# Late keys projected in sixteen pieces of 256 columns, and a reordered beginning

## The diff under test

The late keys are projected as sixteen matmuls of 256 columns, in every second step of pairs 0 and 1, in place of eight of 512 columns in four steps of each. The two steps of pair 0 that take a second maximum unit move from 2 and 6 to 3 and 7. In the beginning, the signs come with the weights `wk0` in one DMA; the query weights of pair 0 are loaded on SP's queue behind the first block of the context; VectorE copies the transposed x out of PSUM in place of ScalarE; the second block of pair 0's keys is projected after the queries; only one key block is projected ahead of the first maximum unit; the warm-up of TensorE runs on another tile and starts as soon as that tile is set. Between the beginning and the pairs, two waits for the last value copies are replaced by one wait per score bank, and the copies that clear the rows of `q_stack` move into the loop of units.

```diff
-LEAD, TURN_STEP, MORE_UNITS = 5, STEPS - 3, (2, 6)
-KEY_STEPS, KEY_PAIRS = (3, 7, 10, 14), (0, 1)
+LEAD, TURN_STEP, MORE_UNITS = 5, STEPS - 3, (3, 7)
+KEY_STEPS, KEY_PAIRS = (0, 2, 4, 6, 8, 10, 12, 14), (0, 1)
...
-            return range(2 * un + 2, 2 * un + 4) if un < 3 else range(0)
+            return range(2 * un + 1, min(2 * un + 3, NPC))
...
-            if at >= 0:
+            if at < 0:
+                engine.wait_ge(s("v_done"), VB - LATE_V + at + 3)
+            else:
...
-            sp.dma_start(w_k0, a["wk0"]).then_inc(s("wk0_in"), 16)
-            for n in range(2):
-                load_context(n)
+            sp.dma_start(w_ks, a["wk0"]).then_inc(s("wk0_in"), 16)
+            load_context(0)
+            sp.dma_start(w_qs, a["wq0"].rearrange("(c p) n -> p c n", p=P)).then_inc(s("w0_in"), 16)
+            load_context(1)
...
-                pool.wait_ge(s("k1_raw"), 2 * c + 2)
+                pool.wait_ge(s("k1_raw"), (c + 1) * (CK // L))
...
-            act.dma_start(signs, a["signs"]).then_inc(s("w0_in"), 16)
-            act.dma_start(w_qs, a["wq0"].rearrange("(c p) n -> p c n", p=P)).then_inc(s("w0_in"), 16)
...
-                act.activation(k_raw1[:, i * PK:(i + 1) * PK], ps[:, score_bank("k", i), :], ACT.Copy
+                act.activation(k_raw1[:, i * L:(i + 1) * L], ps[:, score_bank("k", i), 0:L], ACT.Copy
...
-            act.wait_ge(s("w0_in"), 16 * 2)
+            act.wait_ge(s("wk0_in"), 16)
             stack_high(0)
-            xnT_copy(0, 2)
-            stack_high(1)
             act.wait_ge(s("q_ready"), 1)
             act.activation(q_stack[:, 0, :], ps[:, 1, 0:L], ACT.Copy, scale=signs[:, 3:4]).then_inc(s("q_hi_ready"), 1)
-            for i in range(2):
-                k_high(i)
+            stack_high(1)
+            k_high(0)
...
+            def warm_up(n, bank):
+
+                filled = v_all[:, 0:P // H, :, DH:VW].rearrange("p k h o -> p (k h o)")
+                pe.wait_ge(s("tiles_set"), 1)
+                for _ in range(n):
+                    mm(ps[:, bank, 0:P], filled, filled)
...
-                mm(ps[:, score_bank("k", i), :], w_kv[:, P:2 * P], ct_raw[:, i * PK:(i + 1) * PK]).then_inc(s("k_ready"), 1)
+                mm(ps[:, score_bank("k", i), 0:L], w_kv[:, P:2 * P], ct_raw[:, i * L:(i + 1) * L]).then_inc(s("k_ready"), 1)
...
+            warm_up(12, 7)
             pe.wait_ge(s("ident_ready"), 1)
-            keep_busy(10, 7)
             pe.wait_ge(s("wk0_in"), 16)
             project_pair0(0)
-            transpose_xn(0, 2, between=lambda: project_pair0(1))
-            pe.wait_ge(s("w0_in"), 16 * 2)
+            transpose_xn(0, 2, between=lambda: keep_busy(2, 7))
+            pe.wait_ge(s("w0_in"), 16)
             for c in range(KF):
                 ins = mm(ps[:, 1, 0:L], w_qs[:, c, :], xnT[:, c, :], c == 0, c == KF - 1)
             ins.then_inc(s("q_ready"), 1)
+            project_pair0(1)
             pe.wait_ge(s("wk_in"), 16)
-            for i in range(2):
-                project_k(i)
+            project_k(0)
...
-            pe.wait_ge(s("v_done"), VB - LATE_V)
             max_turn(0)
             for v in range(VB - LATE_V, VB):
                 project_v(v)
-            pe.wait_ge(s("v_done"), VB)
...
+            for h in range(QT):
+                dve.wait_ge(s("ln_tr"), h + 1)
+                dve.tensor_copy(xnT[:, :, h * P:(h + 1) * P], ps[:, 2 + h, 0:D].rearrange("p (c t) -> p c t", c=KF)
+                                ).then_inc(s("xnT_ready"), 1)
```

More of the change, by code:

```diff
@@ L141, in perceiver @@
         ones_r = place("ones_r", S // DH, dt=F32R, rows=DH)
-        w_k0, w_qs, signs = place("w_k0", P), place("w_qs", KF, P), place("signs", 5)
+        w_ks, w_qs = place("w_ks", P + 5), place("w_qs", KF, P)
+        w_k0, signs = w_ks[:, 0:P], w_ks[:, P:]
         cursor[0] = o_raw_at
@@ L684, in _ @@
                         act.dma_start(rows_of.rearrange("(c g) q -> g c q", c=KF), f32(part)).then_inc(s("q_out"), 16)
+                if un in (Q_UNIT + 4, Q_UNIT + 5):
+                    r = HP * (un - Q_UNIT - 4) + ONE_ROW
+                    act.activation(q_stack[r:r + 1, 1:, :], v_all[r:r + 1, 0, 0:1, DH:VW].to_broadcast([1, NP - 1, L]), ACT.Copy,
+                                   scale=0.0).then_inc(s("tiles_set"), 1)
                 if un == Q_UNIT + 6:
@@ L1415, in _ @@
             layernorm(0, X)
-            dve.wait_ge(s("w0_in"), 16 * 2)
-            for i in range(AHEAD):
-                stack_low(i)
+            for h in range(QT):
+                dve.wait_ge(s("ln_tr"), h + 1)
+                dve.tensor_copy(xnT[:, :, h * P:(h + 1) * P], ps[:, 2 + h, 0:D].rearrange("p (c t) -> p c t", c=KF)
+                                ).then_inc(s("xnT_ready"), 1)
+            dve.wait_ge(s("wk0_in"), 16)
+            stack_low(0)
             dve.wait_ge(s("q_hi_ready"), 1)
@@ L1421, in _ @@
                                      ).then_inc(s("q_lo_ready"), 1)
-            for i in range(2):
-                k_low(i)
+            stack_low(1)
+            k_low(0)
             for un in range(UNITS):
@@ L1433, in _ @@
             max_unit(1, 0)
-            dve.wait_ge(s("v_done"), VB)
+            dve.wait_ge(s("v_done"), VB - LATE_V - 1)
             dve.memset(ps[:, PV_BANK, 0:L], 1.0).then_inc(s("tiles_set"), 1)
@@ L1720 @@
         "wqT": get("L0_xattn_Wq").T, "wkvT": get("L0_xattn_Wkv").T, "woT": get("L0_xattn_Wo").T,
-        "wk0": stacked(get("L0_xattn_Wkv").T[:, 0:RP], (0, DH, ONE_ROW + 1)),
+        "wk0": np.concatenate([stacked(get("L0_xattn_Wkv").T[:, 0:RP], (0, DH, ONE_ROW + 1)), stack_signs()], axis=1),
         "wq0": stacked(get("L0_xattn_Wq").T[:, 0:RP], (0, DH, ONE_ROW + 1)),
-        "signs": stack_signs(),
         "wv1": get("L1_xattn_Wv"),
```

## The computation

```python
x = x + _L0_xattn_ref(_layernorm(x), ctx_512, Wq, Wkv, Wo)

def _L0_xattn_ref(x, z, Wq, Wkv, Wo):        # x: (2, 256, 256), z: (2, 4096, 128)
    Q = (x @ Wq.T).reshape(B, xN, NUM_HEADS, HEAD_DIM)
    KV = (z @ Wkv.T).reshape(B, zN, 2, NUM_HEADS, HEAD_DIM)
    K = KV[:, :, 0]
    V = KV[:, :, 1]
    attn = jnp.einsum('bqhd,bkhd->bhqk', Q, K) * SCALE
    attn = jax.nn.softmax(attn, axis=-1)
    O = jnp.einsum('bhqk,bkhd->bqhd', attn, V).reshape(B, xN, DIM)
    return O @ Wo.T
```

## Where the time went without the edit

| | value |
|---|---|
| median of 3 runs (range) | 400.28 us (399.79 to 401.4) |
| the profiled execution, its time | 398.58 us |
| its span on the slowest core (all cores) | 396.6 us (394.0 to 396.6) |
| PE busy | 378.2 us, 95% |
| DVE busy | 283.6 us, 72% |
| ACT busy | 215.8 us, 54% |
| POOL busy | 89.9 us, 23% |
| chain of waits | PE 74%, issue 8%, DVE 8%, ACT 4%, DMA 2% |
| granted PE clock, 50 to 60 us | 0.66 of full |
| granted PE clock, 10 us slices 60 to 110 us | 1.00 |

### Its profile

One profiled execution on the slowest core, in us unless ns is written; L12 is line 12 of the kernel. 1 busy time (PEld: TensorE's weight loads), 2 busy tenths in 40 slices (PEclk: granted clock), 3 DMA queues, 4 the chain that ended last, 5 costly groups with the idle time before them and its releaser, 6 DMA issues.

```text
span 396.6 us, 7590 instructions; the slowest of 8 cores (394.0 to 396.6 us)
## 1 busy us (share of the span) xinstructions
PE 378.2 (95%) x2944; PEld 236.2 (60%) x2944; DVE 283.6 (72%) x400; ACT 215.8 (54%) x403; POOL 89.9 (23%) x123
## 2 busy tenths in 40 slices
PE   6999899999999999999999989989998999999996
PEld 5365544545555555555443766448888989883553
DVE  2778679787899999999702579986688875823331
ACT  4644557878889899999898441111205318112210
POOL 2721213435559100000000017751000006100000
PEclk9999969999999999999999998999999999999999
DMA  7559942564554798891000799003900000191000
GB/s 166 159 100 214 247 117 69 158 187 152 119 145 106 200 253 214 202 225 44 2 0 2 221 325 342 15 0 116 307 3 2 0 2 0 55 321 51 0 2 7
DMA packets 16834, 48.05 MB, mean 121 GB/s; under 512 B 3584, under 2 KB 8832, under 8 KB 15648
## 3 DMA queue, kind: packets, MB, share of 16 engines
q1 hardware_dynamic: 12608, 39.34, 36.8%
q0 software_dynamic: 1952, 6.37, 4.6%
q10 hardware_dynamic: 2240, 1.87, 1.8%
HBM read 37.66 MB, written 7.16 MB: 113 GB/s over the span
## 4 chain that ended last, share of the span: by engine, by line
PE 74%; issue 8%; DVE 8%; ACT 4%; DMA 2%; POOL 1%; ACTq 0%; POOLq 0%; DVEq 0%
PE ps L825 73%; DVE h_st L1479 3%; DVE ps L1473 3%; DMA w_qs<-in_wq 2%; ACT probs L710 2%; PE ps L1311 1%; DVE mxp L1396 1%; ACT probs L714 1%; POOL rstd L508 1%; DVE stats L1365 1%; ACT xnT L625 0%; PE ps L841 0%; ACT v_all L654 0%; POOL qm_lo L610 0%; DVE xn L1374 0%
## 5 line engine op out<-in xcount | busy, mean ns | idle before, releaser
L1396 DVE TENSOR_REDUCE mxp<-ps 128x2 f32<-128x1024 f32 x128 | 155.6, 1225 | 17.5 <-PE ps L825 16.3
L714 ACT ACTIVATE probs<-ps 128x512 f32<-128x512 f32 x224 | 120.2, 599 | 14.0 <-PE ps L825 5.0
L825 PEld LDWEIGHTS ps<-q_stack,k_stack 49*128 49x128 f32 x512 | 61.2, 188 | 56.2 <-ACT probs L714 40.1
L825 PE MATMUL ps<-q_stack,k_stack 49*128 49x256 f32 x512 | 92.4, 312 | 1.5 <-ACT probs L714 0.8
L825 PE MATMUL ps<-k_stack,q_stack 49*128 49x512 f32 x256 | 91.1, 463 | 0.3 <-DVE mxp L1396 0.3
L825 PE MATMUL ps<-probs,v_all 128*17 128x256 f32 x1024 | 81.4, 390 | 0.9 <-ACT o_raw L718 0.6
L825 PEld LDWEIGHTS ps<-k_stack,q_stack 49*128 49x128 f32 x256 | 44.3, 187 | 9.3 <-issue 7.7
L508 POOL TENSOR_TENSOR rstd<-mv,minus_half 128x2 f32<-128x2 f32 x6 | 4.4, 731 | 154.9 <-DVE mv L1368 154.9
L825 PEld LDWEIGHTS ps<-probs,v_all 128*17 128x17 f32 x1024 | 17.0, 95 | 19.3 <-ACT probs L710 1.3
L598 POOL TENSOR_TENSOR hc<-h_st,c_bc 128x256 f32<-128x256 f32 x31 | 21.9, 725 | 17.2 <-DVE h_st L1479 12.4
L825 PE MATMUL ps<-hc,ident 128*128 128x256 f32 x64 | 21.6, 443 | 1.6 <-POOL hc L598 1.0
(11 more groups left out here) (278 smaller groups left out, 567.2 us busy)
## 6 DMA issues: line engine op xcount, KB each, us to landing
w<-in_w SPq DMA_DIRECT2D x8, 2048.0 KB, 15.8
k_stack<-k_parts SPq DMA_DIRECT2D x48, 128.0 KB, 3.5
k_stack<-k_parts SPq DMA_DIRECT2D x48, 64.0 KB, 3.7
ct_raw<-in_ctxT SPq DMA_DIRECT2D x8, 256.0 KB, 8.2
k_parts<-k_hi POOLq DMA_DIRECT2D x4, 512.0 KB, 4.1
k_parts<-k_lo POOLq DMA_DIRECT2D x4, 512.0 KB, 5.1
w_all<-in_packed SPq DMA_DIRECT2D x2, 1006.0 KB, 7.6
k_stack<-k_hi SPq DMA_DIRECT2D x28, 64.0 KB, 3.1
```

Of the source, the lines that this page charges most:

```text
L714: act.activation(probs[:, g % PRING, :], ps[:, score_bank(p, st, j), :], ACT.Exp, scale=SCALE).then_inc(s("p_ready"), 1)
L825: return pe.matmul(out, lhsT, rhs, start=start, stop=stop, skip_group_check=True)
L1396: dve.tensor_reduce(mxp[:, p % 2, :, qt, c:c + 1], ps[:, bank:bank + 2, :], AX.X, ALU.max).then_inc(s("mx_used"), 1)
```

## Measured

Slower: a run takes 1.2% more time than it did.

The changed kernel takes 407.25 us in the median of four executions (404.49 to 410.94); the kernel before, timed with it, 400.84 us. The ratio is 1.0123, 95% interval 1.0085 to 1.0162: about 5 us slower.

A forecast was written before the change was run, and what follows sets the result against it. TensorE was taken to bound the kernel where the change acts. Terms of +1.6, -0.6 and -0.4 us gave +0.6; a possible clock gain pulled the likeliest total to about the old time: 400.2 us, between 397.6 and 402.6.

The forecast's parts named there:

- The keys' price: Pairs 0 and 1: sixteen pieces at about 0.65 us make 10.4 us, 1.9 more than now; little comes back, +1.6 us.
- The beginning's gain: Ahead of the pairs: -0.6 us from an earlier queries' product and -0.4 us from less idling at the first scores.
- both terms: In the beginning: -0.6 us for the queries' product starting sooner, -0.4 us for half the wait at the first scores.
- the earlier product of the queries: Beginning: start near 10.3 us, not 11.48, 1.2 sooner; a moved key block and a smaller gap leave -0.6 us.
- a shorter wait ahead of the first scores: At the first scores: half of TensorE's 0.69 us idling for the last value copy goes, -0.4 us.
- The wait of 0.69 us: TensorE's idling at the first scores for the last value copy; half was to go, -0.4 us.
- The sum: Whole kernel, before any clock effect: +1.6, -0.6 and -0.4 us make +0.6 us.
- The rival I named: Ring of three banks: scores wait for the exponential, 0.15 us more in 32 steps, ending at 404.5 us; no separate chance.
- The step that failed: Clock at 0.66 from 50 to 60 us, slowest core: closing idle spots may return 1 to 3 us, chance one in three.

## Review

### Why the prediction was wrong

I forecast 400.2 us, no real change; the measured time is 407.25 us, a ratio of 1.0123.

**The keys' price was about right.** I reckoned that splitting a key of 512 columns leaves its columns and doubles the switches to full tiles and back, 0.65 us for each piece, and that little of this comes back: +1.6 us in all. In the timeline at full clock a piece takes 0.63 us, for 1.06 of a whole key: 16 x 0.63 - 8 x 1.06 = +1.6 us. Whole kernels give +1.0 to +1.8: cores at full clock took 394.8 us with the changed kernel and 393.0 with the keys and the second maximum units put back, but with the pieces alone they took 394.8 for 393.8 before.

**The beginning's gain was near, with both terms somewhat large.** I counted 0.6 us for the earlier product of the queries and 0.4 for a shorter wait ahead of the first scores, 1.0 together. The wait of 0.69 us did go, but three others, 0.73 us together, came in its place. From median to median over the cores, 0.65 us were gained by the first values product, 0.4 of them by 43 us, ahead of the last value projections, and some 0.2 behind; on the two cores that the timelines show it was 1.11, as I had read only the slowest core of the kernel before, and its cores reached the first maximum unit up to 2.6 us apart. The new beginning alone brought full-clock cores from 393.8 to 393.0.

**The sum was about right where the clock stayed up.** I had +0.6 us; full-clock cores went from 393.8 to 394.8, though only two such core executions of the changed kernel stand behind the second number.

**The rival I named did not act.** I feared that scores would wait behind keys in the ring of three banks. A step behind a piece takes 1.21 us, as before.

**The step that failed is the clock.** I treated the stretch at 0.66 of full clock, from 50 to 60 us, as an effect of the idle spots ahead of the pairs that could only shrink with them, giving back 1 to 3 us one time in three. I asked what makes the clock fall and not what brings it back. Cores still fall near 48 us, now and then, in every kernel (two to five of eight in each profiled execution). What the change took away was an early end of the stretch. In the profiled execution of the kernel before, low stretches ended by 58.5 us: one behind the first whole key, 512 columns over the full array, which stands at 55.7 to 57.8 us on that core, and two just before theirs, behind a step with a second maximum unit. In the changed kernel they lasted 27 and 34 us, and the core with the longer one took 407.8 us beside 395.1 for a core at full clock.

**The main cause of the +1.2%: with late keys in pieces of 256 columns no whole key of 512 columns stands in the steps behind the fall, and a fallen core can stay at 1.2 GHz for tens of microseconds.** These runs show it. The pieces without the new beginning took 409.1 us; the new beginning without the pieces 398.9. Whole keys in steps 0, 4, 8 and 12, all else as in the changed kernel, took 399.0 us. Joining only the first two pieces into one whole key in step 0 and leaving fourteen took 401.1 us. In the traces of these last two all seven low stretches near 48 us were 3.4 us long. Whole keys from step 8 on gave 403.3 us and core clocks that stop at 0.973, some 21 us at half clock, which ends at about that key. And in a kernel with the pieces in the last eight steps, one core stayed low for 61 us, at least 16 of them without any piece: a long stretch does not need a piece in it.

A whole key right behind the fall made the end early in every traced case; it is not the only thing that ends a stretch. Some ended with no key in them: at 55.8 and 56.0 us in the kernel whose keys start in step 8. Nor is a whole key in step 3 proof against all: of 336 core executions of the kernel before, one had a clock of 0.973 and one of 0.965, the latter with 409.0 us, and neither has a trace.

Every execution is as slow as its slowest core. Each of the four of the changed kernel had a core under a clock of 0.98, ten core executions of 32, at least two of them by later layers; of the kernel before it was 2 of 336. That is how the time moves by 5 us while the undisturbed cores move by 1.

The Trainium skill, "TensorE: Matmul & The Clock Gate", Part 1, says: "the default state is throttled, and activity releases the throttle". This case agrees in part: a whole key right behind the fall released it in seven of seven traced stretches, but to be busy was not enough: one core was busy without a pause from 50 to 110 us at a clock of 0.50. That page's section "HAM oscillation — how this bites in real kernels" puts low stretches down to idle gaps. Here that holds at most for the fall: the low stretch itself had none, as TensorE was busy 12.00 of 12 us at a clock of 0.50.

What stays open: why the scores, maximum units and values products, which kept the engine busy at half clock, and even a piece of 256 columns every second step, release the clock only now and then; and what makes some cores fall near 48 us. Short waits of 0.7 to 0.9 us in all stand there in both kernels, but all eight cores of the changed kernel had the same ones (0.73 or 0.74 us idle between 44 and 50 us) and two fell; filling them was not tried. It is open, too, whether pieces behind the fall make a long stretch likelier than no key there: with the same sixteen pieces moved to the last eight steps of each pair the median was 401.1 us in place of 407.3, and 6 of 88 core executions were under 0.98 in place of 10 of 32, but five of eleven executions still took 409.5 us or more. Nor was the move of the second maximum units from steps 2 and 6 to 3 and 7 tested by itself: the kernels with whole keys early had it too and lost nothing, but pieces with the units left in 2 and 6 were not run, and two stretches of the kernel before ended behind such a unit in step 2.

### What to carry to other kernels

Read the span and clock of every core before the mean of anything: a change may leave the program as fast as it was and still make the slowest core slow. Where TensorE's clock can fall, price not only the matmuls that are split or moved but also where the next wide, full-array matmul comes; one of 512 columns in place of two of 256 early in the steps cost nothing extra here and saved 6 us. Splitting a matmul to smooth a pipeline pays its switch twice, here some 0.2 us more for each key (2 x 0.63 for 1.06).

### What the hardware showed unexpectedly

A core can work without a pause at half clock for very long: 61 us in the worst trace. In the changed kernel's profiled execution all four cores of one die also ran a stretch of some 15 us at 0.81 of full clock, together, in a layer that the change does not touch; here core 4 (windows):

```profile
290.00:309.00 19.00, 17.80 (x111) 16.05 (x110) 16.28 (x30) 5.62 (x9) 0.00 (x0) 1.00 0.00 1
310.00:324.00 14.00, 14.00 (x74) 12.60 (x73) 9.73 (x16) 3.79 (x6) 0.00 (x0) 0.81 0.00 1
326.00:340.00 14.00, 13.14 (x92) 11.87 (x92) 9.12 (x20) 9.47 (x24) 8.04 (x9) 1.00 0.01 1
```

That is a third level beside the two, and it took about 3 us from each of these cores (0.19 of 15.2 us). The Trainium skill, "TensorE: Matmul & The Clock Gate", Part 1, names a peak-current limiter that takes a whole die to 13/16, 0.8125; the level and the four cores together agree with it, and it explains nothing of the slowdown, as the slowest cores were on the other die.
